# One addition of the last feed-forward stage, moved from VectorE to GpSimd

## The chip, the cores and the metric

One core of a Trainium2 chip runs the whole program. The metric is device microseconds from start to end of one execution, lower being better. Engines are named as in the profile: PE (TensorE, matmuls and transposes; PEld is its weight load), DVE (VectorE), ACT (ScalarE), POOL (GpSimd), SP (SyncE, here only a queue of DMAs).

## The reference

The input is x, 32 sequences of 128 tokens of 128 numbers. Two blocks are applied, each with a residual:

```
x = x + expert_ffn(wavelet_gate(x, cond))        # 32 experts, top 4 by group, capacity, plus a shared expert
x = x + trunk(recurrence(x, cond))               # tanh recurrence over tokens, then two transformer layers

def _layer(x, ...):                               # twice
    x = x + local_attention(shift_token(x) ...) @ wo
    h = layernorm(shift_token(x)) * lg + lb
    a, g = split(h @ w1 + b1)
    x = x + (a * gelu(g)) @ w2 + b2
```

What matters here is the outermost residual: the output is (the x that the expert block left) + (the result of the trunk). The kernel keeps the first in a tile called `x2T`, "the expert branch" of the change's title.

## The kernel before, in words

The program has four phases. The first computes the gate and sends tokens to experts, the second runs the experts, the third gathers their results, adds them into `x2T` and runs the recurrence, and the last, `trunk_phase`, runs the two transformer layers. Each engine has its own queue of instructions, written out by hand in program order, and engines wait for each other on semaphores only.

The feed-forward part of a layer (`feed` on each engine) runs over J = 8 turns, j = 0 to 7, of four sequences each, 512 token columns. Its result in a tile is laid out with the 128 features in partitions and 512 = (4 sequences x 128 tokens) along the free axis. The hidden width of 341 is cut into chunks 0, 1 and 2 of 128, 128 and 85. In a turn:

- PE: `hidden(j, u, c)` does six matmuls for a chunk (lines 1416, 1417 and 1420); the second layer is three matmuls (line 1452), with the return transposes of the next turn, `back` (line 1405), put between the second and the third; `tokens(j+2)` (line 1396) transposes the inputs of a later turn. `hidden(j, u, 2)` waits until `gate(j, 0)` has freed the PSUM bank that it overwrites.
- ACT: `gelu` (line 1629), and `high` (line 1622), which makes the high half of the normalised input.
- DVE: `moments` (line 1883, four instructions), `deviation` (1888 and 1891), `gate` (1912, product of the two hidden halves), `normal` (1897, four instructions), `low` (1905), and `add_up` (1923, a pair of instructions that add bias and residual to the second layer's result).
- POOL: `power(j)` (line 1171), a reciprocal root of 4 numbers per partition; `normal` waits for it.

The order on DVE within a turn is `deviation(j+1)`, `gate(j, 1)`, `normal(j+1)`, `gate(j, 2)`, `low(j+1)`, `add_up(j)`, `moments(j+2)`, `gate(j+1, 0)`. In the last turns the functions that would serve a turn after the seventh are left out.

In the last layer (`final`) `add_up(j)` writes its pair into `res`, a tile with two halves used in turn, and then DVE adds the expert branch to it (line 1928). `x2T` is laid out `[feature, token, sequence]`, 32 sequences side by side, so the 4 x 128 block of a turn is read in steps of 32 elements. `res` and `ot` lie in the memory of `kT` and `qT`, which the profile names. PE then transposes `res` back to tokens (`outward`, line 1434, four transposes); in PE's queue `outward(j-1)` stands between `hidden(j, u, 1)` and `hidden(j, u, 2)`, and `outward(7)` at the very end. ACT copies the result to SBUF (line 1638), and SP sends it to the output (line 1078).

Both feed-forward stages have this structure. In the first, POOL and PE also run early work of the next attention part, and nothing is added from `x2T`.

Of the kernel before, what the change touches and what calls it, by code (L numbers as in the profile page):

```python
# [15 lines left out]
ALU, ACT = mybir.AluOpType, mybir.ActivationFunctionType  # L16
# [12 lines left out]
DEPTH = 2  # L29
# [50 lines left out]
class Chain:  # L80
# [11 lines left out]
    def wait(self, n):  # L92
        self.eng.wait_ge(self.sem, self.before + n)
# [105 lines left out]
J = NG  # L199
# [739 lines left out]
def wanted(layer, g, early):  # L939

    return 0 <= g < J and (early or layer == 0 or g > 0)
# [52 lines left out]
def trunk_phase(nc, r, xl, x2T, out):  # L994
# [4 lines left out]
    with ExitStack() as ctx:  # L999
# [25 lines left out]
        res, ot = kT[:, 0, 0:2, :], qT[:, 0, 0:2, :].rearrange("p u (b d) -> p u b d", b=4)  # L1025
# [14 lines left out]
        def half(b, j):  # L1040

            return 2 * b + j
# [5 lines left out]
        def last_use(layer, g):  # L1048

            return max([item[layer][x, g, c] for x in "kqv" for c in range(4)])  # L1050

        def last_norm(layer, g):

            return max([item[layer]["rq", g, 0]] + [item[layer]["rk", g, c] for c in range(4)])

        @block.sync
        def _(sp):
            ov = out.rearrange("(j b) n d -> j n b d", b=4)

            def attention(layer):  # L1060
                a = at[layer]

                def swap(w, g, c):
                    n = number[layer][w, g, c]
                    sp.wait_ge(a.u, n + 1)
                    if n >= HOPS:
                        sp.wait_ge(a.add, n - HOPS + 1)
                    for lo, hi in ((0, 32), (32, 0), (64, 96), (96, 64)):
                        sp.dma_start(t2[lo:lo + 32, n % HOPS, :], ut[hi:hi + 32, n % HOPS, :]).then_inc(a.swap[n % HOPS], 16)  # L1069

                for w, g, c in number[layer]:
                    swap(w, g, c)

            for layer in range(DEPTH):
                attention(layer)
            for j in range(J):
                sp.wait_ge(ff[DEPTH - 1].ot, j + 1)
                sp.dma_start(ov[j], ot[:, j % 2, :, :]).then_inc(s_out[j % 2], 16)
            for u in range(2):
                sp.wait_ge(s_out[u], 16 * (J // 2))  # L1080

        @block.gpsimd
        def _(pool):
            def attention(layer):
                a = at[layer]

                def low_part(g, early=False):
                    if not wanted(layer, g, early):
                        return
                    pool.wait_ge(a.hh, g + 1)  # L1090
                    if g >= 2:
                        pool.wait_ge(a.fill, last_use(layer, g - 2) + 1)
                    pool.tensor_tensor(hl[:, g % 2, :, :], xl[:, 4 * g:4 * g + 4, 0:N], hh[:, g % 2, :, :],
                                       ALU.subtract).then_inc(a.hl, 1)

                def root_low(g, early=False):
                    if not wanted(layer, g, early):
                        return
                    pool.wait_ge(a.rh, g + 1)
                    if g >= 1:  # L1100
                        pool.wait_ge(a.fill, last_norm(layer, g - 1) + 1)
                    pool.tensor_tensor(rl[:, :], rr[:, :], rh[:, :], ALU.subtract).then_inc(a.rl, 1)

                def add(w, g, c, early=False):
                    if not wanted(layer, g, early):
                        return
                    n = number[layer][w, g, c]
                    to = (kT if w == "k" else qT)[:, g % 2, c, :]
                    pool.wait_ge(a.rel, item[layer][w, g, c] + 1)
                    pool.wait_ge(a.swap[n % HOPS], 64 * (n // HOPS + 1))  # L1110
                    pool.tensor_tensor(to, to, t2[:, n % HOPS, :], ALU.add).then_inc(a.add, 1)  # L1111

                def divide(b, j):
                    if not 0 <= b < B:
                        return
                    pool.wait_ge(a.rinv, half(b, j) + 1)
                    pool.tensor_tensor(pr[:, b % 2, j, :, :], pr[:, b % 2, j, :, :],  # L1117
                                       rinv[:, b % 2, j, :, None].to_broadcast([N, 4, N]), ALU.mult).then_inc(a.P, 1)

                def slot(s):  # L1120
                    g, u = divmod(s, 4)
                    if u == 0:
                        add("k", g + 1, 0)
                        add("k", g + 1, 2)
                        divide(s + 1, 0)
                        divide(s + 1, 1)
                        add("q", g + 1, 0)
                    elif u == 1:
                        root_low(g + 1)
                        low_part(g + 2)  # L1130
                        divide(s + 1, 0)
                        add("q", g + 1, 2)
                        add("q", g + 1, 3)
                        divide(s + 1, 1)
                        divide(s + 2, 0)
                    elif u == 2:
                        divide(s + 1, 1)
                        add("k", g + 2, 3)
                        add("q", g + 2, 1)
                        divide(s + 2, 0)  # L1140
                    else:
                        add("k", g + 2, 1)
                        divide(s + 1, 1)

                def early(j):
                    if j == 1:
                        low_part(0, True)
                    elif j == 2:
                        add("k", 0, 0, True)
                        add("k", 0, 1, True)  # L1150
                        add("k", 0, 2, True)
                    elif j == 3:
                        add("k", 0, 3, True)
                        add("q", 0, 0, True)
                    elif j == 4:
                        add("q", 0, 1, True)
                        add("q", 0, 2, True)
                    elif j == 5:
                        add("q", 0, 3, True)
                    elif j == 6:  # L1160
                        root_low(0, True)

                return slot, early

            def feed(layer, early):
                f = ff[layer]

                def power(j, u):
                    pool.wait_ge(f.vs, j + 1)
                    wait(pool, f.ht, j - 1)  # L1170
                    pool.tensor_tensor(rs[:, u, :], vs[:, u, :], minus_half[:, :], ALU.pow).then_inc(f.rs, 1)  # L1171

                power(0, 0)
                for j in range(J):
                    if j + 1 < J:
                        power(j + 1, (j + 1) % 2)
                    if early:
                        early(j)

            pool.memset(minus_half[:, :], -0.5).then_inc(s_mh, 1)  # L1180
            pool.wait_ge(s_mh, 1)
            first, _ = attention(0)
            second, early = attention(1)
            for s in range(AFIRST, ALAST):
                first(s)
            feed(0, early)
            for s in range(SECOND, ALAST):
                second(s)
            feed(1, None)

        @block.tensor
# [489 lines left out]
        def _(dve):  # L1681
# [194 lines left out]
            def feed(layer):  # L1876
                f = ff[layer]
                final = layer == DEPTH - 1
# [36 lines left out]
                def add_up(j, u):  # L1915
                    wait(dve, f.d, j + 1)
                    dv = p_d[:, :].rearrange("p (b n) -> p b n", b=4)
                    rv = res[:, u, :].rearrange("p (b n) -> p b n", b=4)
                    if final:
                        wait(dve, f.r, j - 1)  # L1920
                    for rows, o in HALVES:
                        xv = xl[rows, 4 * j:4 * j + 4, o:o + N]
                        ins = dve.scalar_tensor_tensor(out=rv[rows] if final else xv, in0=dv[rows],  # L1923
                                                       scalar=r.b2[rows, layer:layer + 1], in1=xv, op0=ALU.add, op1=ALU.add)
                    ins.then_inc(f.x, 1)
                    if final:
                        dve.wait_ge(f.x, j + 1)
                        dve.tensor_tensor(rv, rv, x2T[:, :, 4 * j:4 * j + 4].rearrange("p n b -> p b n"),
                                          ALU.add).then_inc(f.res, 1)

                def head(s):
                    if s == 31:
# [78 lines left out]
```

## Time and profile before

| | us |
|---|---|
| median of 3 runs | 1209.95 |
| lowest, highest run | 1208.53, 1212.96 |
| the profiled execution | 1208.22 |
| its span in the trace | 1206.4 |
| DVE busy over the span | 864.9 |
| POOL busy over the span | 659.0 |
| PE busy over the span | 925.8 |

The span is the time between the first and the last instruction of the trace; 1.8 us of the profiled execution lie outside it. All times of rows below are microseconds from the start of this span. The last feed-forward stage fills the time from about 1126 us to its end. Busy times are sums over a program with very different stages, so they say little of this one.

### The profile page before, as it was taken

The page shows a single profiled execution, that of the slowest core. Times are in us where ns is not written, and L with a number is a line of the kernel's source. Part 1 is how long each engine was busy: PE and PEld are TensorE (multiplying, and loading weights), DVE is VectorE, ACT ScalarE, POOL GpSimd, SP SyncE. Part 2 cuts the span into 40 slices and gives each one's busy share as a digit, 9 for nine tenths or more (in the row PEclk, how much of TensorE's full clock was granted, in tenths as well). Part 3 has the DMA queues.
Part 4 walks back from the last instruction along what each step waited for, and adds up shares of the span by engine and source line. Part 5 has one row for each costly group of instructions (what it writes and reads, how often), then busy time and mean ns, then how long its engine had stood idle before and what let it go on. Part 6 is the DMA issues. An engine that isn't in the chain of part 4 may idle for free.

```text
span 1206.4 us, 21158 instructions
## 1 busy us (share of the span) xinstructions
PE 925.8 (77%) x5937; PEld 668.8 (55%) x5937; DVE 864.9 (72%) x2061; ACT 606.7 (50%) x1747; POOL 659.0 (55%) x631
## 2 busy tenths in 40 slices
PE   7332310999935666568999999989989999999887
PEld 5100100999924555435777767655557767776654
DVE  6676630677744444358999999579789999996786
ACT  3312200344412222227888888833478888888332
POOL 1577776344367777446666666413156666664110
PEclk9555555799955555579999999999999999999999
DMA  9971111777611111122222222002022222220001
GB/s 268 257 197 51 49 51 44 193 250 248 210 49 53 52 52 52 36 70 71 71 71 71 71 72 71 2 11 60 1 71 71 71 71 72 71 72 1 10 27 35
DMA packets 107435, 100.31 MB, mean 83 GB/s; under 512 B 29666, under 2 KB 78028, under 8 KB 107340
## 3 DMA queue, kind: packets, MB, share of 16 engines
q1 hardware_dynamic: 99004, 82.18, 25.4%
q0 software_dynamic: 8192, 16.76, 4.7%
q8 instruction: 43, 0.70, 0.2%
q14 instruction: 52, 0.43, 0.1%
q10 hardware_dynamic: 144, 0.25, 0.1%
HBM read 33.94 MB, written 31.65 MB: 54 GB/s over the span
## 4 chain that ended last, share of the span: by engine, by line
PE 40%; DVE 7%; issue 5%; ACT 2%; POOL 2%; SPq 1%; DMA 0%; DVEq 0%; POOLq 0%
PE tr_p_s L1273 5%; PE tr_p_t L1284 5%; PE tr_ring L1312 4%; PE tr_p_o L1300 4%; PE tr_ring L1215 3%; PE tr_p_o L1452 2%; PE tr_ring L1218 2%; PE tr_p_s L1269 2%; PE tr_ring L1216 2%; PE tr_ring L1256 1%; SPq L1069 1%; PE tr_ring L1237 1%; DVE tr_kT L1923 1%; PE tr_ring L1226 1%; DVE tr_stats L1883 1%
## 5 line engine op out<-in xcount | busy, mean ns | idle before, releaser
L1542 ACT ACTIVATE tr_pr<-tr_p_s,tr_bias,tr_sc 128x128 f32<-128x128 f32 x512 | 227.0, 458 | 12.7 <-DVE tr_bias L1771 12.4
L1117 POOL TENSOR_TENSOR tr_pr<-tr_pr,tr_rinv 128x512 f32<-128x512 f32 x128 | 132.5, 1041 | 114.0 <-DVE tr_rinv L1779 113.9
L301 POOL DMA_INDIRECT xbuf<-ds_x1tok,ds_dest x128 | 130.3, 1018 | 74.7 <-issue 40.0
L786 POOL DMA_INDIRECT rc_rows<-obuf,r_ix x128 | 125.5, 980 | 48.6 <-issue 38.7
L894 ACT ACTIVATE rc_hr<-rc_p_w,r_bias 128x32 f32<-128x32 f32 x128 | 36.7, 287 | 142.2 <-PE rc_p_w L877 142.2
L1111 POOL TENSOR_TENSOR tr_kT<-tr_kT,tr_t 128x512 f32<-128x512 f32 x64 | 81.6, 1276 | 45.8 <-DMA tr_t<-tr_ut 43.6
L1542 ACT ACTIVATION_READ_ACCUMULATOR tr_pr<-tr_p_s,tr_bias,tr_sc 128x1 f32 x512 | 105.6, 206 | 0.0
L1698 DVE TENSOR_TENSOR tr_ut<-tr_ring,r_tab 128x512 f32<-128x512 f32 x128 | 87.5, 684 | 19.8 <-ACT tr_sq L1503 16.1
L1553 ACT ACTIVATE tr_prT<-tr_p_t 128x512 f32<-128x512 f32 x128 | 77.1, 602 | 45.9 <-PE tr_p_t L1284 45.5
L1111 POOL TENSOR_TENSOR tr_qT<-tr_qT,tr_t 128x512 f32<-128x512 f32 x64 | 87.5, 1377 | 21.7 <-DMA tr_t<-tr_ut 20.3
L1766 DVE TENSOR_REDUCE tr_nm<-tr_p_s 128x4 f32<-128x512 f32 x128 | 81.9, 680 | 22.7 <-PE tr_p_s L1273 22.5
L1503 ACT ACTIVATE tr_sq<-tr_ring 128x512 f32<-128x512 f32 x128 | 76.4, 599 | 36.6 <-PE tr_ring L1218 31.7
L877 PE MATMUL rc_p_w<-rc_hr,r_Wh 128*128 128x32 f32 x254 | 71.2, 374 | 24.7 <-ACT rc_hr L894 24.7
L1284 PE MATMUL tr_p_t<-r_cst,tr_pr 128*128 128x128 f32 x512 | 81.5, 282 | 4.9 <-ACT tr_prT L1553 3.5
L877 PEld LDWEIGHTS rc_p_w<-rc_hr,r_Wh 128*128 128x128 f32 x254 | 66.3, 321 | 33.5 <-ACT rc_hr L894 33.5
L1273 PEld LDWEIGHTS tr_p_s<-tr_kT,tr_qT 64*128 64x128 f32 x1024 | 62.5, 188 | 27.5 <-issue 27.5
L1171 POOL TENSOR_TENSOR tr_rs<-tr_vs,tr_minus_half 128x4 f32<-128x4 f32 x16 | 16.2, 1014 | 111.5 <-DVE tr_vs L1891 111.5
L1273 PE MATMUL tr_p_s<-tr_kT,tr_qT 64*128 64x128 f32 x1024 | 74.7, 286 | 0.0
L1300 PE MATMUL tr_p_o<-tr_prT,tr_vt 128*64 128x128 f32 x1024 | 70.0, 279 | 1.4 <-ACT tr_prT L1553 1.4
L1284 PEld LDWEIGHTS tr_p_t<-r_cst,tr_pr 128*128 128x128 f32 x512 | 56.5, 140 | 25.2 <-issue 12.1
L1215 PE MATMUL tr_ring<-tr_hh,r_wqkv_high 128*128 128x512 f32 x128 | 60.3, 471 | 11.7 <-DVE tr_kT L1700 4.1
L1300 PEld LDWEIGHTS tr_p_o<-tr_prT,tr_vt 128*64 128x64 f32 x1024 | 54.6, 137 | 21.3 <-issue 17.1
(225 smaller groups left out, 2376.0 us busy)
## 6 DMA issues: line engine op xcount, KB each, us to landing
tr_t<-tr_ut SPq DMA_DIRECT2D x512, 64.0 KB, 2.0
xbuf<-ds_zero SPq DMA_DIRECT2D x5, 2048.0 KB, 17.5
ex_xe<-xbuf SPq DMA_DIRECT2D x32, 320.0 KB, 3.1
obuf<-ex_oe SPq DMA_DIRECT2D x32, 320.0 KB, 2.3
ex_we<-in_L_ffn_w SPq DMA_DIRECT2D x96, 64.0 KB, 2.5
ds_xtok<-in_x SPq DMA_DIRECT2D x4, 512.0 KB, 6.1
xbuf<-ds_x1tok,ds_dest POOLq DMA_INDIRECT x128
r_xc<-in_x SPq DMA_DIRECT2D x4, 512.0 KB
```

The lines of the kernel that those rows point to most:

```text
L301: pool.indirect_dma_start(xbuf, bass.IndirectOffsetOnAxis(ap=dest[:, b, k:k + 1], axis=0), x1tok[:, b, :], None, bounds_check=SLOTS - 1, o ...
L786: pool.indirect_dma_start(rows[:, u, k, :], None, obuf, bass.IndirectOffsetOnAxis(ap=r.ix[:, c, k:k + 1], axis=0)).then_inc(s_g[u], 16)
L877: pe.matmul(p_w[u % 2][:, B * t:B * t + B], Wh[:, :], prev, start=False, stop=True, skip_group_check=True).then_inc(s_mm, 1)
L1111: pool.tensor_tensor(to, to, t2[:, n % HOPS, :], ALU.add).then_inc(a.add, 1)
L1117: pool.tensor_tensor(pr[:, b % 2, j, :, :], pr[:, b % 2, j, :, :], rinv[:, b % 2, j, :, None].to_broadcast([N, 4, N]), ALU.mult).then_inc( ...
L1215: pe.matmul(to[:, :], r.wqkv_high[:, layer, q:q + 128], high, start=True, stop=False)
L1273: m = pe.matmul(to[j][:, 128 * c:128 * c + 128], qT[rows, g % 2, c, toks], kT[rows, g % 2, c, toks], start=False, stop=True, skip_group_ch ...
L1284: t = pe.transpose(p_t[:, 128 * c:128 * c + 128], pr[:, b % 2, j, c, :], ident)
L1300: m = pe.matmul(p_o[64 * j:64 * j + 64, 128 * c:128 * c + 128], vt[:, g % 2, u, DH * h:DH * h + DH], prT[:, j, c, :], start=True, stop=Tru ...
L1542: e = act.activation(pr[:, b % 2, j, c, :], p_s[half(b, j) % 3][:, 128 * c:128 * c + 128], ACT.Exp, scale=sc8[:, g % 2, u, j, c:c + 1], bi ...
L1698: dve.tensor_tensor(ut[:, n % HOPS, :].rearrange("p (b n) -> p b n", b=4), src, r.tab[:, layer, t + 1, None, :].to_broadcast([128, 4, N]), ...
L1766: m = dve.tensor_reduce(nm[:, b % 2, j, :], p_s[half(b, j) % 3][:, :].rearrange("p (c n) -> p c n", c=4), X, ALU.max, negate=True)
```

## The change

POOL takes over the addition of the expert branch in the last layer's feed-forward stage. The function `total(j)` waits for the semaphore `f.x`, which DVE's pair of line 1923 raises, adds, and raises `f.res`, for which PE's `outward` waits as before. In POOL's queue `total(j-1)` stands ahead of `power(j+1)`, and `total(7)` at the end. DVE's instruction and its wait are removed. The tiles, the operands and their order, and all other queues stay as they are.

```diff
--- before.py
+++ after.py
@@ -1170,12 +1170,22 @@
                     wait(pool, f.ht, j - 1)
                     pool.tensor_tensor(rs[:, u, :], vs[:, u, :], minus_half[:, :], ALU.pow).then_inc(f.rs, 1)
 
+                def total(j):
+                    rv = res[:, j % 2, :].rearrange("p (b n) -> p b n", b=4)
+                    pool.wait_ge(f.x, j + 1)
+                    pool.tensor_tensor(rv, rv, x2T[:, :, 4 * j:4 * j + 4].rearrange("p n b -> p b n"),
+                                       ALU.add).then_inc(f.res, 1)
+
                 power(0, 0)
                 for j in range(J):
+                    if layer == DEPTH - 1 and j >= 1:
+                        total(j - 1)
                     if j + 1 < J:
                         power(j + 1, (j + 1) % 2)
                     if early:
                         early(j)
+                if layer == DEPTH - 1:
+                    total(J - 1)
 
             pool.memset(minus_half[:, :], -0.5).then_inc(s_mh, 1)
             pool.wait_ge(s_mh, 1)
@@ -1923,10 +1933,6 @@
                         ins = dve.scalar_tensor_tensor(out=rv[rows] if final else xv, in0=dv[rows],
                                                        scalar=r.b2[rows, layer:layer + 1], in1=xv, op0=ALU.add, op1=ALU.add)
                     ins.then_inc(f.x, 1)
-                    if final:
-                        dve.wait_ge(f.x, j + 1)
-                        dve.tensor_tensor(rv, rv, x2T[:, :, 4 * j:4 * j + 4].rearrange("p n b -> p b n"),
-                                          ALU.add).then_inc(f.res, 1)
```

## Rows read from the trace of the kernel before

**Rows 1.** Chain of waits, turn 1 of the last stage: start us, length us, what.

```profile
1136.18 1.11 issue
1137.30 0.89 DVE tr_stats L1883 x4
...
1140.51 1.72 PE tr_p_o L1452 x4
1142.23 0.45 PE tr_ring L1405 x4
```

**Rows 2.** Timeline, turn 1: start us, busy us, engine, line, operands [idle before, releaser].

```profile
1134.60 1.50 DVE L1923 SCALAR_TENSOR_TENSOR tr_kT<-tr_p_o,r_b,xl 64x512 f32<-64x512 f32 x2
...
1136.14 0.69 ACT L1629 ACTIVATE tr_vt<-tr_p_t,r_b1l 128x512 f32<-128x512 f32 x1 [2.23 <-PE tr_p_s L1420]
1136.14 1.13 DVE L1928 TENSOR_TENSOR tr_kT<-tr_kT,x2T 128x512 f32<-128x512 f32 x1
...
1137.32 0.42 PEld L1434 LDWEIGHTS tr_ring<-r_cst,tr_kT 128*128 128x128 f32 x4 [0.26 <-DVE tr_kT L1928]
...
1138.11 0.73 DVE L1912 SCALAR_TENSOR_TENSOR tr_pr<-tr_p_s,r_b1l,tr_vt 128x512 f32<-128x512 f32 x1
...
1138.89 0.46 PE L1416 MATMUL tr_p_t<-tr_hh,r_w1g_low 128*85 128x512 f32 x1 [0.91 <-DVE tr_pr L1912]
...
1139.16 0.17 DVE L1891 TENSOR_SCALAR tr_vs<-tr_mv 128x4 f32<-128x4 f32 x1
...
1139.41 1.01 POOL L1171 TENSOR_TENSOR tr_rs<-tr_vs,tr_minus_half 128x4 f32<-128x4 f32 x1 [8.38 <-DVE tr_vs L1891]
...
1140.45 1.36 DVE L1897 TENSOR_SCALAR tr_kT<-tr_ring,tr_mv,tr_rs 128x128 f32<-128x128 f32 x4 [0.46 <-POOL tr_rs L1171]
...
1143.99 1.50 DVE L1923 SCALAR_TENSOR_TENSOR tr_kT<-tr_p_o,r_b,xl 64x512 f32<-64x512 f32 x2
```

**Rows 3.** Timeline, turn 7 and the end of the kernel.

```profile
1190.89 1.51 DVE L1923 SCALAR_TENSOR_TENSOR tr_kT<-tr_p_o,r_b,xl 64x512 f32<-64x512 f32 x2
...
1194.37 0.46 PE L1416 MATMUL tr_p_t<-tr_hh,r_w1g_low 128*85 128x512 f32 x1
...
1198.71 1.51 DVE L1923 SCALAR_TENSOR_TENSOR tr_kT<-tr_p_o,r_b,xl 64x512 f32<-64x512 f32 x2 [1.22 <-PE tr_p_o L1452]
1200.26 1.02 DVE L1928 TENSOR_TENSOR tr_kT<-tr_kT,x2T 128x512 f32<-128x512 f32 x1
1201.34 0.42 PEld L1434 LDWEIGHTS tr_ring<-r_cst,tr_kT 128*128 128x128 f32 x4 [3.50 <-DVE tr_kT L1928]
```

**Rows 4.** Groups by line and shape, whole span: busy us, mean ns | idle before.

```profile
L1111 POOL TENSOR_TENSOR tr_kT<-tr_kT,tr_t 128x512 f32<-128x512 f32 x64 | 81.6, 1276 | 45.8 <-DMA tr_t<-tr_ut 43.6 <-DVE tr_vt L1709 1.3 <-DVE tr_qT L1700 0.3
...
L1905 DVE TENSOR_TENSOR tr_hl<-tr_ring,tr_hh 128x512 fp32r<-128x512 f32 x16 | 11.1, 692 | 15.4 <-PE tr_ring L1405 13.5 <-ACT tr_hh L1622 1.9
...
L1928 DVE TENSOR_TENSOR tr_kT<-tr_kT,x2T 128x512 f32<-128x512 f32 x8 | 8.8, 1106 | 0.3
...
L336 ACT ACTIVATE x2T<-ds_p_t 128x512 f32<-128x512 f32 x8 | 8.2, 1024 | 25.3 <-PE ds_p_t L403 25.3
...
L324 ACT ACTIVATE ds_x1T<-ds_p_t 128x512 f32<-128x512 f32 x8 | 4.8, 597 | 13.3 <-PE ds_p_t L364 13.3
```

**Rows 5.** Timeline, POOL beside DVE, first feed-forward stage and second attention stage.

```profile
820.57 1.27 POOL L1111 TENSOR_TENSOR tr_kT<-tr_kT,tr_t 128x512 f32<-128x512 f32 x1 [1.71 <-DMA tr_t<-tr_ut]
...
821.06 0.69 DVE L1905 TENSOR_TENSOR tr_hl<-tr_ring,tr_hh 128x512 fp32r<-128x512 f32 x1 [0.78 <-PE tr_ring L1405]
...
1083.49 1.72 POOL L1111 TENSOR_TENSOR tr_qT<-tr_qT,tr_t 128x512 f32<-128x512 f32 x1
1084.12 1.64 DVE L1736 SCALAR_TENSOR_TENSOR tr_rr<-tr_nw,tr_r 128x512 f32<-128x512 f32 x1
```

## The prediction

> **What bounds the kernel now.** Read the chain of waits first: in the last feed-forward stage, from 1136 us to the end of the span, it says which engine releases which. The reader is to see one pattern of some 9.4 us that repeats once a turn and goes back and forth: a piece called "issue" of 1.11 us, the statistics (DVE), the second-layer matmuls and the return transposes (PE), and again DVE [rows 1]. No engine sets this stage alone; it is set by this loop of waits. Then the timeline of one turn says what the 1.11 us is: it begins just when the pair L1923 of `add_up(0)` has ended (1134.60 + 1.50 = 1136.10) and DVE runs the addition of `x2T`, L1928, for 1.13 us, with the statistics `moments` right behind it at 1137.30 [rows 1, 2]. Only after these come `gate(1, 0)`, 1138.11 to 1138.84, and the hidden matmuls of chunk 2, which PE starts at 1138.89 after 0.91 us idle, released by that gate [rows 2]. So the added tensor lies between `add_up` and the gate that PE wants next. From one pair L1923 to the next it is 1143.99 - 1134.60 = 9.39 us [rows 2].
>
> Call E the end of the pair L1923, and H the start of the hidden matmuls of chunk 2. In turn 1, H - E = 1138.89 - 1136.10 = 2.79 us [rows 2]; turns 2 to 6 have the same order and the same waits. Turn 7 has neither `moments` nor `deviation` in it: E = 1190.89 + 1.51 = 1192.40, H = 1194.37, so H - E = 1.97 [rows 3]. At the very end the path is `add_up(7)`, L1928, the transposes: E = 1198.71 + 1.51 = 1200.22, transposes at 1201.34, 1.12 us behind it [rows 3]. These three distances are all that the change can move.
>
> **What is removed.** Eight DVE additions of mean 1106 ns [rows 4]. In a turn DVE's next work would begin 1137.30 - 1136.14 = 1.16 us earlier [rows 1, 2]. The activation that `gate(1, 0)` needs has ended by 1136.14 + 0.69 = 1136.83, and the gate would now start near 1138.11 - 1.16 = 1136.95, so it can use all of that [rows 2]. Were the gate the only thing in front of H, H - E would be 1.63 us.
>
> **What is put in its place.** POOL does the addition, for a time D that no row shows. It starts 0.08 us behind DVE (as the power L1171 does: `deviation` ends at 1139.16 + 0.17 = 1139.33, POOL starts at 1139.41), and its end is seen elsewhere after 0.03 us (L1171 to L1897: 1139.41 + 1.01, then 1140.45) to 0.06 us (DVE to PE at the end: 1200.26 + 1.02, then 1201.34) [rows 2, 3]; I take 0.05. PE's queue is in order: `outward(j-1)` stands between the hidden matmuls of chunks 1 and 2, so H waits now for POOL and then for four transposes, 0.45 us when they run back to back (the return transposes) [rows 1]. Before, these transposes ran at 1137.32, while the gate was still to come, and cost the path nothing [rows 2]: that was their cover, and it goes. So after the change H - E is the larger of 1.63 and 0.08 + D + 0.05 + 0.45 = 0.58 + D.
>
> The terms are then: six turns (1 to 6) gain 2.79 - 0.58 - D = 2.21 - D each; turn 7 gains 1.97 - 0.58 - D = 1.39 - D; the tail gains 1.12 - 0.13 - D = 0.99 - D. The sum is **15.64 - 8 D** us. It is zero at D = 1.96.
>
> **D, from both sides.** Below: POOL's addition of two contiguous 128x512 tensors takes 1276 ns [rows 4]. But `x2T` is stored token-major, and the operand is read in steps of 32 elements (128 bytes). What such steps cost is seen on two other engines: ScalarE's write into the same tile takes 1024 ns, the contiguous copy of the same size 597; VectorE's L1928 takes 1106, a contiguous tensor_tensor of the same size 692 [rows 4]. Both pay 0.41 to 0.43 us. As a surcharge on POOL: 1.28 + 0.42 = 1.70 us. As a factor (1106 / 692 = 1.60): 2.04 us. I take 1.70, because two engines whose contiguous times differ paid the same amount, and keep 1.28 and 2.04 as ends. With D = 1.70 the turns 1 to 6 gain 0.51 each (3.06), turn 7 loses 0.31, the tail loses 0.71: a gain of **2.0 us**. With 1.28 it is 5.4 us gained, with 2.04 it is 0.7 us lost.
>
> The Trainium skill, GPSIMD Engine Reference, section "Performance pitfalls for Q7 kernels", speaks against this change: a read whose byte step is over 8 costs about half as much again per element. As an estimate by that page D would be 1.28 x 1.5 = 1.91 us and the sum 0.3 us gained instead of 2.0. The row of POOL is contiguous and cannot settle it.
>
> **What else hangs on it.** `total(j-1)` is ahead of `power(j+1)` in POOL's in-order queue. That power waits for `deviation(j+1)`, which ended 3.23 us behind E (1139.33 - 1136.10) and, 1.16 earlier, will end 2.07 behind it; POOL is free again 0.08 + D = 1.78 behind E, so the power isn't held up unless D is over 2.07. POOL had waited 8.38 us in front of it, so the room is there [rows 2]. `normal(j+1)`, which needs the power, ended at 1140.45 + 1.36 = 1141.81 with the return transposes at 1142.23 [rows 1, 2]; it moves up by about 1.0 us, more than H does, so it stays off the path. Behind H everything (activation, matmuls, L1905, `add_up`) follows H. `res` has two halves, and `add_up(j)` waits for the transposes of `outward(j-2)`, a turn old. SP's queue issues the output a little later or earlier, as the transposes do; only the last one counts, and it is in the tail term.
>
> **The sum.** The profiled execution took 1208.22 us (span 1206.4, 1.8 around it): 1206.2 after. Against the median of the runs shown, 1209.95, it is 1207.9. The profiled one lies at the low edge of the runs (1208.53 to 1212.96), so I forecast **1207.5**.
>
> **Rivals.**
> Strides are free on POOL. D = 1.28, gain 5.4, 1204.6 against the median. For: a slower engine may hide the slower read. Against: both engines that show such a step pay for it. Chance 0.14.
>
> Strides cost by a factor, by DVE's ratio 2.04. Loss of 0.7, 1210.7. For: POOL reads both operands of every element itself, and is already 1276 to DVE's 692 [rows 4]. Against: the surcharge was the same amount on the two engines seen. Chance of D between 1.96 and 2.71: 0.20.
>
> Slower than before: POOL's strided read is dearer than any row here, D over 2.71. The place is PE, idle in front of L1434 in every turn and in the tail. The sum decides from D = 1.96 on (slower at all) and passes 0.5% (6.05 us) at 2.71; D = 3.0 gives 8.4 lost, 1218.4. For it: no POOL instruction of this trace reads in steps, and an operation of POOL can be far from its size (the power takes 1.01 us for four elements a partition) [rows 2]. Against: it would need a surcharge over three times that of both other engines. Chance 0.09.
>
> The two engines hold each other up. In the attention stage a DVE instruction with two operands in SBUF, L1736, takes 1.64 us beside POOL's L1111, itself 1.72 [rows 5]. Were DVE held until POOL ends, `moments` would start at 0.08 + D and H - E would be 1.78 + (1138.89 - 1137.30) = 3.37, a loss of 0.58 in six turns, some 0.6 in turn 7 and 0.71 in the tail: 4.8 lost, 1214.8. Against: DVE's L1905, one operand in PSUM, runs wholly inside a POOL L1111 (821.06 to 821.75 in 820.57 to 821.84) and takes its usual 0.69, POOL its usual 1.27 [rows 4, 5]; the work that DVE does beside the new addition (`moments`, `gate`) reads PSUM likewise. Chance 0.04. The Trainium skill, SBUF — State Buffer, section "Who interferes with whom", says the same: a VectorE instruction contends with a GpSimd read only with two SBUF inputs (or in a two-port mode). The trace agrees with 1.64 against 0.69 us.
>
> **How the numbers follow.** Likeliest, D from 1.4 to 1.96: 0.53; the rivals 0.14, 0.20, 0.09 and 0.04. The own range of the likeliest is 1205.5 to 1210 with the spread of the medians. The range to hold 8 in 10 takes in both bounds of D and a run-to-run shift of about 1.5 us at either end (the three runs span 4.4): 1203.2 to 1212.2. A measurement of this kernel can tell about 0.5%, 6 us, from no change. Faster by more needs D under 1.20, below the contiguous time, or luck in the runs: 0.06. Slower by more is the dear read, with a little of the hold-up: 0.11. Within 0.5%: 0.83.
>
> **What would show it.** Eight POOL additions of about 1.7 us; none of DVE reading `x2T`; in turns 1 to 6 `gate(j, 0)` ends 1.6 us behind E, PE is idle in front of L1434 and not in front of L1416, H - E is 2.3 us and a turn takes 8.9 us; turn 7 has H - E of 2.3; the last transposes begin 1.8 us behind the last L1923; L1883 and L1912 keep their times. Wrong it would be by a D outside 1.3 to 2.7, a DVE time that grows beside POOL, or a power that starts late.

## The result, and the profile after

| | before | after |
|---|---|---|
| median of 20 runs, us | 1211.47 | 1207.08 |
| lowest, highest run | 1203.51, 1218.96 | 1201.34, 1215.14 |
| ratio, 95% interval | | 0.9965 [0.9950, 0.9979] |
| the profiled execution, and its span | 1208.22, 1206.4 | 1206.34, 1204.6 |

The change makes the kernel faster by 0.35%, with an interval from 0.2% to 0.5%: less than the 0.5% taken as the bound, and on the side that was forecast. Lines of the changed kernel are ten higher for PE and ACT (1434 is now 1444, 1416 is 1426, 1638 is 1648) and for DVE up to its pair (1883 is 1893, 1891 is 1901, 1912 is 1922, 1923 is 1933); POOL's addition is line 1176.

Turn 1 in the timeline after the change (columns as in [rows 2], to which these lines answer):

```profile
1135.49 1.50 DVE L1933 SCALAR_TENSOR_TENSOR tr_kT<-tr_p_o,r_b,xl 64x512 f32<-64x512 f32 x2
...
1137.03 0.89 DVE L1893 BATCH_NORM_STATS2 tr_stats<-tr_ring 128x6 f32<-128x128 f32 x4
...
1137.08 1.58 POOL L1176 TENSOR_TENSOR tr_kT<-tr_kT,x2T 128x512 f32<-128x512 f32 x1 [5.15 <-DVE tr_kT L1933]
...
1137.95 0.75 DVE L1922 SCALAR_TENSOR_TENSOR tr_pr<-tr_p_s,r_b1l,tr_vt 128x512 f32<-128x512 f32 x1
...
1138.71 0.42 PEld L1444 LDWEIGHTS tr_ring<-r_cst,tr_kT 128*128 128x128 f32 x4 [0.76 <-POOL tr_kT L1176]
...
1139.02 0.17 DVE L1901 TENSOR_SCALAR tr_vs<-tr_mv 128x4 f32<-128x4 f32 x1
1139.10 0.15 PEld L1426 LDWEIGHTS tr_p_t<-tr_hh,r_w1g_low 128*85 128x85 f32 x1
1139.13 0.47 PE L1426 MATMUL tr_p_t<-tr_hh,r_w1g_low 128*85 128x512 f32 x1
...
1139.27 1.02 POOL L1171 TENSOR_TENSOR tr_rs<-tr_vs,tr_minus_half 128x4 f32<-128x4 f32 x1 [0.61 <-DVE tr_vs L1901]
...
1144.23 1.50 DVE L1933 SCALAR_TENSOR_TENSOR tr_kT<-tr_p_o,r_b,xl 64x512 f32<-64x512 f32 x2
```

The reader is to see who waits for whom now. The pair L1933 ends at 1136.99 (E). `moments` starts 0.04 behind it in place of 1.20, and the gate of chunk 0 has ended at 1138.70, before PE needs it. PE stands idle in front of the outward transposes (L1444), released by POOL, and no longer in front of L1426. H is 1139.13, so H - E = 2.14 us, against 2.79 before [rows 2], and from pair to pair it is 8.74 us against 9.39.

Turn 7 and the end of the kernel (same columns; they answer to [rows 3]):

```profile
1187.89 1.51 DVE L1933 SCALAR_TENSOR_TENSOR tr_kT<-tr_p_o,r_b,xl 64x512 f32<-64x512 f32 x2
...
1191.49 0.47 PE L1426 MATMUL tr_p_t<-tr_hh,r_w1g_low 128*85 128x512 f32 x1
...
1195.83 1.51 DVE L1933 SCALAR_TENSOR_TENSOR tr_kT<-tr_p_o,r_b,xl 64x512 f32<-64x512 f32 x2 [1.22 <-PE tr_p_o L1462]
1197.42 1.52 POOL L1176 TENSOR_TENSOR tr_kT<-tr_kT,x2T 128x512 f32<-128x512 f32 x1 [6.41 <-DVE tr_kT L1933]
1198.99 0.71 PEld L1444 LDWEIGHTS tr_ring<-r_cst,tr_kT 128*128 128x128 f32 x4 [4.03 <-POOL tr_kT L1176]
1199.00 1.11 PE L1444 MATMUL tr_ring<-r_cst,tr_kT 128*128 128x128 f32 x4 [3.21 <-POOL tr_kT L1176]
```

In turn 7 H - E is 1191.49 - 1189.40 = 2.09, longer than the 1.97 before. At the end the transposes start 1198.99 - 1197.34 = 1.65 us behind the pair, against 1.12; and the four of them take 1.11 us, where they took 0.66 before.

The span wanders by some us between executions ahead of this stage: `add_up(0)` starts at 1134.60 before, at 1135.49 here, at 1131.72 in another execution of the same changed kernel. So each trace is read by its stage time **S**, from the start of `add_up(0)` in the last feed-forward stage to the end of the span. Before it is 71.80 us: six turns of 9.38 on average, turn 7 of 7.82, and 7.69 from `add_up(7)` to the end. After it is 69.11: six turns of 8.73, turn 7 of 7.94, and 8.77. The six turns gain 3.9, turn 7 loses 0.1, the end loses 1.1, and 2.7 us are left.

### The profile page after: what moved, and what is told of

It is laid out like the page before. It is cut to its first block, busy times and chain, and to the rows that moved or that the text cites. A ratio compares the mean times of both kernels' runs of the same rounds, so it can differ in the third digit from the quotient of the medians.

```text
span 1204.6 us, 21098 instructions
## 1 busy us (share of the span) xinstructions
PE 920.9 (76%) x5877; PEld 669.7 (56%) x5937; DVE 857.8 (71%) x2053; ACT 607.4 (50%) x1747; POOL 670.0 (56%) x639
## 4 chain that ended last, share of the span: by engine, by line
PE 39%; issue 7%; DVE 5%; ACT 2%; POOL 2%; SPq 1%; DMA 0%; POOLq 0%; DVEq 0%
PE tr_p_s L1283 5%; PE tr_p_t L1294 5%; PE tr_ring L1322 4%; PE tr_p_o L1310 4%; PE tr_ring L1225 3%; PE tr_ring L1228 2%; PE tr_ring L1226 2%; PE tr_p_s L1279 2%; PE tr_p_o L1462 2%; PE tr_ring L1266 1%; PE tr_ring L1247 1%; SPq L1069 1%; ACT tr_pr L1552 1%; PE tr_ring L1236 1%; PE tr_ring L1267 1%
## 5 line engine op out<-in xcount | busy, mean ns | idle before, releaser
L1322 PE MATMUL tr_ring<-tr_oT,r_wo 128*128 128x256 f32 x256 | 60.6, 379 | 0.0
```

What stands on the lines that cost most here:

```text
L1322: m = pe.matmul(to[:, 0:256], r.wo[:, layer, c, :], oT[:, p % 2, c, :, :].rearrange("p b n -> p (b n)"), start=(c == 0), stop=(c == 3))
```

## The experiments

Each kernel of an experiment ran 9 to 12 times, with 20 to 35 runs of the kernel before beside it, and one of its executions was profiled. S and its parts are all from the timelines. "Addition" is the median time of one; "last transposes" is the busy time of the last four:

| kernel | ratio, 95% interval | turns 1 to 6 | turn 7 | end | S | addition | last transposes |
|---|---|---|---|---|---|---|---|
| before | 1 | 9.38 | 7.82 | 7.69 | 71.80 | DVE 1.12 | 0.66 |
| after | 0.9965 [0.9950, 0.9979] | 8.73 | 7.94 | 8.77 | 69.11 | POOL 1.56 | 1.11 |
| e1_again | 0.9973 [0.9954, 0.9993] | 8.74 | 7.95 | 8.70 | 69.08 | POOL 1.56 | 1.12 |
| e2_late_two | 1.0015 [0.9998, 1.0033] | 9.39 | 7.95 | 8.29 | 72.55 | both | 0.65 |
| e3_first_six | 0.9954 [0.9932, 0.9975] | 8.74 | 7.80 | 8.18 | 68.42 | both | 1.11 |
| e4_contiguous | 0.9956 [0.9938, 0.9974] | 8.46 | 7.69 | 8.18 | 66.61 | POOL 1.29 | 0.78 |
| e5_lag2 | 0.9956 [0.9933, 0.9979] | 8.36 | 7.00 | 8.69 | 65.85 | POOL 1.58 | 1.11 |
| e6_lag2_dve | 1.0017 [0.9996, 1.0038] | 9.38 | 7.82 | 7.75 | 71.84 | DVE 1.12 | 0.66 |
| e7_lag2_last_dve | 0.9950 [0.9931, 0.9969] | 8.36 | 7.02 | 7.97 | 65.15 | POOL 1.59, last DVE 1.02 | 0.82 |
| e8_lag2_dve_gap | 0.9943 [0.9920, 0.9966] | 8.36 | 7.01 | 8.19 | 65.39 | DVE 1.04 | 1.11 |
| e9_pool_twice | 1.0078 [1.0053, 1.0103] | 10.21 (one 11.80) | 9.41 | 10.21 | 82.45 | POOL 3.08 | 1.12 |
| e10_lag2_after_gate | 0.9981 [0.9961, 1.0000] | 9.25 | 7.13 | 8.20 | 70.82 | DVE 1.10 | 1.11 |

**e1_again: the changed kernel once more.** No edit.

> The changed kernel once more, to see how steady its stage time is. Call S the time from the start of add_up(0) in the last feed-forward stage to the end of the span: 71.8 us before, 69.1 in the profile of after. Theory (six turns of 9.38 us become 8.73, turn 7 loses 0.12, the end loses 1.1): S is 69.1 within 0.2 again, and the ratio of times is about 1 - 2.7/1211 = 0.998. Rival (part of the measured 4.4 us comes from somewhere else in the program): the ratio stays near 0.9965 and another stage of the profile is shorter by 1.5 us.

S came out at 69.08, the turns at 8.74: in these two traces the stage repeats to 0.03 us. The ratio, 0.9973, lies between what S gives (0.9978) and the first measurement, and both intervals hold both. The rival isn't borne out by it, though not excluded either: the first 1131 us differ by some us between executions of one kernel, so a difference of 1.5 us in them can't be read from single traces.

**e2_late_two and e3_first_six: the change split by turns.** POOL adds for the turns named and DVE for the rest; for the first of them:

```diff
 # pool
-                    if layer == DEPTH - 1 and j >= 1:
+                    if layer == DEPTH - 1 and j >= 1 and j - 1 >= J - 2:     # e3: j - 1 < J - 2
                         total(j - 1)
...
 # dve, in add_up, where the kernel before has it
+                    if final and j < J - 2:                                   # e3: j >= J - 2
+                        dve.wait_ge(f.x, j + 1)
+                        dve.tensor_tensor(rv, rv, x2T[...], ALU.add).then_inc(f.res, 1)
```

> POOL adds only in the last two of the eight turns (j = 6 and 7), DVE in the six others. Theory: turns 1 to 6 stay at 9.38 us, turn 7 grows from 7.82 to 7.94, the end from 7.69 to 8.77, of which 0.45 is that the last four transposes take 1.11 us instead of 0.66 at a lower granted clock; S = 73.0 against 71.8 before: slower by 1.2 us. Rival (the lower clock at the end is due to PE's idle time in all turns of the changed stage): the last transposes take 0.66 us here and S = 72.5.

> POOL adds in the first six turns (j = 0 to 5), DVE in the last two. Theory: turns 1 to 6 take 8.73 us, turn 7 and the end are as before the change (7.82 and 7.69, last transposes 0.66); S = 67.9, 3.9 us less than before and 1.2 less than with the whole change. Rival (the clock at the end follows from the whole stage): the last transposes take 1.1 us and S = 68.4.

The turns did as the theory says: 9.39 and 7.95 in the first, 8.74 and 7.80 in the second. All of the gain is in turns 1 to 6, and turn 7 and the end pay. The theory's second part fell: the lower clock at the end doesn't go with POOL. In e2, with POOL's late addition and PE 3.20 us idle, the last transposes took 0.65; in e3, with DVE's addition and 2.67 us idle, 1.11. Before the change PE was idle for just as long and they took 0.66. The last transposes of the kernel before, and then of e3_first_six:

```profile
1201.34 0.66 PE L1434 MATMUL tr_ring<-r_cst,tr_kT 128*128 128x128 f32 x4 [2.67 <-DVE tr_kT L1928]
```

```profile
1198.75 1.11 PE L1444 MATMUL tr_ring<-r_cst,tr_kT 128*128 128x128 f32 x4 [2.67 <-DVE tr_kT L1938]
```

The granted clock in windows across the end, of after and then of e2_late_two (columns: window, length, busy us (count) of PE, PEld, DVE, ACT, POOL, granted clock as a share of full, DMA share, GB/s):

```profile
1196.00:1198.00 2.00, 0.00 (x0) 0.00 (x0) 1.33 (x2) 0.00 (x0) 0.58 (x1) 1.00 0.00 0
1198.00:1199.00 1.00, 0.00 (x1) 0.01 (x1) 0.00 (x0) 0.00 (x0) 0.94 (x1) 0.68 0.00 0
1199.00:1200.00 1.00, 1.00 (x4) 0.71 (x4) 0.00 (x0) 0.00 (x0) 0.00 (x0) 0.50 0.00 0
```

```profile
1199.00:1200.00 1.00, 0.13 (x1) 0.13 (x2) 0.00 (x0) 0.00 (x0) 0.82 (x1) 1.00 0.00 0
1200.00:1201.00 1.00, 0.53 (x4) 0.29 (x4) 0.00 (x0) 0.43 (x1) 0.00 (x0) 1.00 0.00 0
1201.00:1202.00 1.00, 0.00 (x0) 0.00 (x0) 0.00 (x0) 0.16 (x1) 0.00 (x0) 0.59 0.00 0
```

The clock goes from full (2.4 GHz) to half (1.2 GHz) while PE is idle, in after ahead of the transposes, in e2 behind them, though PE had been idle equally long. The price is 0.45 us (1.11 against 0.66). A single trace with or without it says nothing of where the addition is done; it has to be taken out before S is compared. By the rival S = 72.5 and 68.4 were expected, and 72.55 and 68.42 came out, but its reason, PE's idle time over the whole stage, isn't borne out either: from 1140 to 1194 us PE is busy for 49.20 us before the change and for 52.91 in e5_lag2 (below), which idles less and had 1.11 at the end, and e10_lag2_after_gate with 49.63 had 1.11 as well. What decides is open.

**e4_contiguous: POOL's addition without the steps.** It adds the values of other tokens.

```diff
-                    pool.tensor_tensor(rv, rv, x2T[:, :, 4 * j:4 * j + 4].rearrange("p n b -> p b n"),
+                    pool.tensor_tensor(rv, rv, x2T[:, 16 * j:16 * j + 16, :].rearrange("p n b -> p (n b)").rearrange("p (b n) -> p b n", b=4),
```

> The changed kernel, but POOL reads a contiguous block of 512 elements of x2T in place of the one in steps of 32 elements, so it adds other tokens' values than the reference's. Theory (D sets H - E as 0.58 + D, and the step costs what lies between 1.28 and the measured 1.57): D = 1.28, H - E = 1.86, a turn takes 8.45 us, S = 69.1 - 8 x 0.29 = 66.8. Rival (the step costs nothing on POOL and 1.57 is the time of this addition beside DVE in this stage): D = 1.57 and S = 69.1. Second rival (DVE's gate and not POOL sets H already): D falls but a turn stays at 8.73.

```profile
1143.53 1.29 POOL L1176 TENSOR_TENSOR tr_kT<-tr_kT,x2T 128x512 f32<-128x512 f32 x1 [5.25 <-DVE tr_kT L1933]
...
1144.88 0.42 PEld L1444 LDWEIGHTS tr_ring<-r_cst,tr_kT 128*128 128x128 f32 x4 [0.57 <-POOL tr_kT L1176]
...
1145.29 0.47 PE L1426 MATMUL tr_p_s<-tr_hh,r_w1g_low 128*85 128x512 f32 x1
```

The addition is back at 1.29, within the time of POOL's other contiguous additions [rows 4], and each turn is shorter by just that: 8.73 to 8.46. So the step of 32 elements costs POOL 0.27 us for 512 elements, and D sets the turn one for one. Both rivals fell.

**e5_lag2: PE no longer waits for POOL.** The same two edits are in PE's `turns` and in ACT's. They are also in e6, e7, e8 and e10; e6 has them on the kernel before, with DVE's addition left where it was.

```diff
                         hidden(j, u, 1)
-                        if final and j >= 1:
-                            outward(j - 1)
+                        if final and j >= 2:
+                            outward(j - 2)
...
                     if final:
+                        outward(J - 2)
                         outward(J - 1)
```

> The changed kernel, with the transposes and the copy of outward one turn later: outward(j-2) stands where outward(j-1) stood, and outward(6) and outward(7) at the end. Theory (PE's in-order wait for POOL ahead of the hidden matmuls is all that D costs in a turn; with it gone gate(j, 0) sets H, E + 1.76): a turn takes 8.73 - 0.38 = 8.35 us, turn 7 7.1, S = 66.0 (65.6 if the clock stays up at the end), 5.8 us less than before the change. Rival (the gain of the whole change is spent because the path behind it, power and normal, is next): turns stay above 8.6 and S above 67.5.

> The kernel before, DVE adding ahead of moments as ever, with only the transposes one turn later. Theory (DVE's addition holds up moments and gate, and the transposes cost the path nothing): a turn stays at 9.38, turn 7 at 7.8, S = 71.8. Rival (part of what the later transposes bring is PE's own time, not the wait for POOL): a turn falls by up to 0.4.

Timeline of a turn of e5_lag2:

```profile
1143.71 1.50 DVE L1935 SCALAR_TENSOR_TENSOR tr_kT<-tr_p_o,r_b,xl 64x512 f32<-64x512 f32 x2
...
1145.29 1.59 POOL L1176 TENSOR_TENSOR tr_kT<-tr_kT,x2T 128x512 f32<-128x512 f32 x1 [5.14 <-DVE tr_kT L1935]
...
1146.17 0.75 DVE L1924 SCALAR_TENSOR_TENSOR tr_pr<-tr_p_s,r_b1l,tr_vt 128x512 f32<-128x512 f32 x1
1146.22 0.59 PEld L1444 LDWEIGHTS tr_ring<-r_cst,tr_kT 128*128 128x128 f32 x4
...
1146.97 0.15 PEld L1426 LDWEIGHTS tr_p_s<-tr_hh,r_w1g_low 128*85 128x85 f32 x1 [0.16 <-DVE tr_pr L1924]
```

PE runs the transposes, of the turn before, while POOL still adds. H is 1146.97, 1.76 us behind E (1145.21), and its releaser is DVE's gate again; the turn takes 8.36. With DVE's addition left where it was (e6) the same move changes nothing: 9.38 and S 71.84. So the later transposes bring nothing of their own; what they remove is the way over POOL and the transposes ahead of H, which was 0.38 us longer than the way over the gate (2.14 against 1.76) in the changed kernel.

**e7_lag2_last_dve: the last addition on DVE.** As e5, and `total(7)` is DVE's, with a wait for `f.res` at 7 ahead of it, so that the count can't run ahead of POOL's.

> As the one with POOL and the transposes a turn later, but the last addition (j = 7) is DVE's, with a wait that keeps the order of the counts. Theory: turns 8.35 and 7.1 as there, the end shorter by the 0.53 us between POOL's and DVE's addition, S = 65.4, 6.4 us less than before. Rival (the end depends on the clock alone): the last transposes start 1.65 us behind the last pair as with POOL.

Turns as in e5, and the last transposes start 1.18 us behind the last pair (1193.73 + 1.51 = 1195.24, then 1196.42), against 1.65 with POOL, so the rival fell. The end is 7.97 against 8.69: 0.29 of it is the clock (0.82 against 1.11), the rest the shorter addition. S is 65.15, as expected within 0.3.

**e8_lag2_dve_gap: no addition on POOL.** Transposes as in e5; POOL's additions are taken out, and DVE adds a turn late, ahead of `low`. The last addition (j = 7) stands right behind its pair, as in the kernel before.

```diff
                         gate(j, u, 2)
+                        if final and j >= 1:
+                            total(j - 1)
                         if j + 1 < J:
                             low(j + 1, 1 - u)
                         add_up(j, u)
```

> No POOL addition: DVE adds total(j-1) between gate(j, 2) and low(j+1), where it was idle for 1.28 us in the changed kernel, and the transposes come a turn later. Theory (what gains is that the addition leaves the way between add_up and gate, not that POOL does it): most of the gain is kept; the addition of 1.12 us starts behind gate(j, 2), ends about 0.3 us too late for low, so a turn takes 8.65 and S = 66.4. Rival (DVE's total work sets the turn): a turn stays near 9.4.

```profile
1148.60 1.37 DVE L1909 TENSOR_SCALAR tr_kT<-tr_ring,tr_mv,tr_rs 128x128 f32<-128x128 f32 x4 [0.42 <-POOL tr_rs L1171]
...
1149.88 0.74 DVE L1924 SCALAR_TENSOR_TENSOR tr_pr<-tr_p_s,r_b1l,tr_vt 85x512 f32<-85x512 f32 x1
...
1150.54 1.05 DVE L1946 TENSOR_TENSOR tr_kT<-tr_kT,x2T 128x512 f32<-128x512 f32 x1
1150.84 0.60 ACT L1633 ACTIVATE tr_hh<-tr_ring 128x512 fp32r<-128x512 f32 x1 [1.47 <-PE tr_ring L1415]
1151.53 0.69 DVE L1917 TENSOR_TENSOR tr_hl<-tr_ring,tr_hh 128x512 fp32r<-128x512 f32 x1
```

The mechanism held and the size was a miss, in the kernel's favour: the turn is 8.36, not 8.65. The addition takes 1.04 us there, not 1.12, its record begins 0.08 before the gate's ends, and `low` starts 0.09 behind ACT's result (1151.44), as in e5. It fits the idle time of DVE whole. Of all kernels this has the lowest ratio, 0.9943 [0.9920, 0.9966]; the intervals of e5, e7 and e8 overlap, and S puts e7 and e8 within 0.3 us of each other, of which the clock at the end is as much.

**e10_lag2_after_gate: the same addition at another place.** As e8, but `total(j)` stands behind `gate(j+1, 0)`.

```diff
                         if j + 1 < J:
                             gate(j + 1, 1 - u, 0)
+                            if final:
+                                total(j)
```

> DVE adds total(j) behind gate(j+1, 0) and ahead of deviation(j+2), the transposes one turn later, no POOL addition. It clears the way from add_up to the gate just as well as the other kernels with later transposes, but it delays deviation by 1.1 us. Theory (the addition must be off both ways, to the gate and by deviation, power and normal to the back transposes; the second has next to no slack once a turn takes 8.36): a turn goes back to 9.4, turn 7 is 7.0, S = 71.0. Rival (only the way to the gate matters): a turn takes 8.36 and S = 65.5.

```profile
1153.66 1.37 DVE L1909 TENSOR_SCALAR tr_kT<-tr_ring,tr_mv,tr_rs 128x128 f32<-128x128 f32 x4 [0.46 <-POOL tr_rs L1171]
1154.95 0.74 DVE L1924 SCALAR_TENSOR_TENSOR tr_pr<-tr_p_s,r_b1l,tr_vt 85x512 f32<-85x512 f32 x1
1155.08 0.42 PEld L1415 LDWEIGHTS tr_ring<-r_cst,tr_kT 128*128 128x128 f32 x4 [1.49 <-DVE tr_kT L1909]
```

The turn is 9.25 (9.4 expected, 8.36 by the rival), S 70.82. PE's weight load in front of the return transposes now stands idle for 1.49 us, until `normal` (L1909) ends, against 0.47 in e8. So there are two ways round the loop, from `add_up` to the gate and from `deviation` by the power and `normal` to the return transposes, and an addition that is off one and on the other gains next to nothing: DVE's total work is the same in e8 and e10, and they differ by 0.9 us a turn.

**e9_pool_twice: a dear POOL addition.** POOL adds once into a tile that nobody reads and then as it should.

```diff
                     pool.wait_ge(f.x, j + 1)
+                    pool.tensor_tensor(sq[:, j % 2, :].rearrange("p (b n) -> p b n", b=4), rv,
+                                       x2T[:, :, 4 * j:4 * j + 4].rearrange("p n b -> p b n"), ALU.add)
                     pool.tensor_tensor(rv, rv, x2T[...], ALU.add).then_inc(f.res, 1)
```

> The changed kernel, but POOL does the strided addition twice, once into a tile that nobody reads and then as before, so D is about 3.1 us instead of 1.57. This is the forecast's rival of a dear POOL read, put there. Theory (S = 71.8 - (15.64 - 8 D), with the power's delay still off the path): H - E = 3.7, a turn takes 10.25, S = 80.9 (81.3 with the lower clock at the end), ratio 1.007. Rival (from D = 2.07 on the late power sets normal and with it the turn): a turn takes more than 10.5 and the back transposes wait for normal.

```profile
1160.78 1.50 DVE L1935 SCALAR_TENSOR_TENSOR tr_kT<-tr_p_o,r_b,xl 64x512 f32<-64x512 f32 x2
...
1162.36 1.58 POOL L1176 TENSOR_TENSOR tr_sq<-tr_kT,x2T 128x512 f32<-128x512 f32 x1 [7.64 <-DVE tr_kT L1935]
...
1163.23 0.75 DVE L1924 SCALAR_TENSOR_TENSOR tr_pr<-tr_p_s,r_b1l,tr_vt 128x512 f32<-128x512 f32 x1
1163.89 1.53 POOL L1178 TENSOR_TENSOR tr_kT<-tr_kT,x2T 128x512 f32<-128x512 f32 x1
1163.90 0.37 DVE L1900 BATCH_NORM_AGGREGATE tr_mv<-tr_stats 128x2 f32<-128x6 f32 x4
1164.31 1.13 DVE L1903 TENSOR_SCALAR tr_vs<-tr_mv 128x4 f32<-128x4 f32 x1
1165.36 0.74 DVE L1924 SCALAR_TENSOR_TENSOR tr_pr<-tr_p_s,r_b1l,tr_vt 128x512 f32<-128x512 f32 x1
1165.47 0.42 PEld L1446 LDWEIGHTS tr_ring<-r_cst,tr_kT 128*128 128x128 f32 x4 [2.37 <-POOL tr_kT L1178]
...
1165.52 1.02 POOL L1171 TENSOR_TENSOR tr_rs<-tr_vs,tr_minus_half 128x4 f32<-128x4 f32 x1
...
1166.58 1.37 DVE L1909 TENSOR_SCALAR tr_kT<-tr_ring,tr_mv,tr_rs 128x128 f32<-128x128 f32 x4 [0.48 <-POOL tr_rs L1171]
...
1168.65 0.14 PEld L1417 LDWEIGHTS tr_ring<-r_cst,tr_kT 128*128 128x128 f32 x1 [0.24 <-issue]
```

The turn takes 10.21 (10.25 was expected), turn 7 and the end 9.41 and 10.21, the ratio is 1.0078: past the break-even the sum holds as well, and the forecast's slower rival would have been real with such a D. The rival fell: the power starts 3.24 us behind E (1165.52 - 1162.28), 1.0 later than in the changed kernel, but `normal` has ended at 1167.95, 0.7 us ahead of the return transposes (L1417), which don't wait for it. One turn took 11.80, with a mean granted clock of 0.86 in it against 1.00 in its neighbours. Without its extra 1.6 us S, 82.45, would be 80.9; with the lower clock at the end 81.3 was expected. And a thing that nothing ahead of it showed: DVE's `deviation`, an addition of one constant to four numbers, took 1.13 us instead of 0.17, and ended with POOL (1163.89 + 1.53 = 1165.42).

## Why the prediction was right, point by point

**The number** is nearer than the working deserves. 1207.5 was forecast and the median is 1207.08, but the forecast gain was 2.0 us and the medians differ by 4.4: the three runs that the forecast started from have a median of 1209.95, the twenty of the result 1211.47. That the low start and the small gain nearly cancel is luck. What can be judged is the stage, term by term.

**The loop and its two waits** held as put. The gate's side of H was forecast at 1.63 and was 1.76 (e5, where nothing else is in front of it); the POOL side at 0.58 + D was 2.14 with D = 1.58, so 0.56 + D. e4, after and e9 give D of 1.29, 1.56 and 3.08 and turns of 8.46, 8.73 and 10.21: the turn follows D by 0.27 for 0.27 and by 1.48 for 1.52.

**D was mis-sized.** 1.70 was taken and 1.56 measured; the surcharge for the steps is 0.27 us (e4), two thirds of what DVE and ACT pay [rows 4], and it is a price of its own, neither a factor of 1.6 nor free. The sum 15.64 - 8 D gives 3.2 us for 1.56, where 2.0 stood.

**The end had a term too few.** With its own D of 1.52 the tail formula gives a loss of 0.53, and 1.65 - 1.12 = 0.53 it was. But the end grew by 1.08 in the trace: 0.45 of it are the transposes at half clock, and 0.1 lies behind them. Six turns + 3.9, turn 7 - 0.12 (formula - 0.15), the end - 1.08: 2.7 us. The two misses go against each other, and that the traced gain is as near to the 2.0 forecast as it is comes partly from that.

**What was costed at nothing** stayed so: the power starts 0.61 us behind POOL's addition, waiting for DVE; `moments` and the gates keep 0.89 and 0.75 beside the addition; in the turns nothing is seen to wait for SP's queue.

**The page on byte steps.** The Trainium skill, GPSIMD Engine Reference, section "Performance pitfalls for Q7 kernels", would have made it 1.91 by half as much again. The trace has 1.56 for 1.29, a fifth more: for an addition with one operand of two in steps, the measurement decides.

**The hold-up** of POOL and DVE didn't occur in the changed kernel, but the reason given was too wide. It was said that DVE's work beside the addition reads PSUM; `deviation` doesn't, and it escaped because it starts at 1139.02, 0.36 us behind POOL's end (1138.66). With D at 3.08 it was held by about 1 us (e9). The Trainium skill, SBUF — State Buffer, section "Who interferes with whom", lists `tensor_scalar` among the operations that can enter a two-port mode and then contend with GpSimd, where the one that issued second is blocked until the other's instruction ends. The trace agrees with it for this one, 1.13 against 0.17 us.

**Unexplained** is only the medians' 4.4 us against the traces' 2.7; the intervals allow for it (0.9965 and 0.9973, both including 0.9978). For each of the other kernels too, the ratio that its change of S alone gives, such as 1 - 6.41/1211 = 0.9947 for e8, lies within its interval, so no run calls for a cause outside this stage.

## What to carry to other kernels

An instruction that moves to another engine gains what it blocked on the old engine and loses its new duration where the consumer's in-order queue meets it: work both out from the same point in a turn, as max(other way, lag + D), and look whether the consumer can take it one turn later, which here hid D altogether in the turns. Before using a slower engine, look for idle time of the old one that lies off every way round the loop; here, with the later transposes, the same addition in DVE's gap ahead of `low` was worth as much as POOL's, and right behind the gate almost nothing. In the last turn there is nothing left to hide behind, so the last piece belongs to the fast engine.

## What the runs showed of the hardware that was not expected

- The clock of PE falls to half (1.2 GHz) at the end of the kernel, where PE has little left to do, at a point that isn't fixed by the length of the idle stretch ahead of the last transposes: after 3.2 us idle these take 1.11 us in one kernel and 0.65 in another, after 2.67 us idle 1.11 and 0.66. Of the twelve traces seven have 1.11 or 1.12, three 0.65 or 0.66, and two lie between (0.78 and 0.82).
- A DVE tensor_scalar of 4 numbers per partition, source and result in SBUF, ends only with POOL's addition (1.13 us instead of 0.17), while four bn_aggr, which read from SBUF as well, keep their 0.37 beside it.
- DVE's strided addition takes 1.12 us ahead of `moments`, 1.10 behind the gate and 1.04 ahead of `low`: the same instruction in three places. Why wasn't tried.
